# A block with linear attention and an expert layer: a deeper opening, and low halves by TensorE and ScalarE

## The chip, the cores and the metric

One Trainium2 chip, all 8 of its cores, one launch. The metric is the device time in microseconds of the slowest core. Each core has TensorE (PE), VectorE (DVE), ScalarE (ACT), GpSimd (POOL) and SyncE (SP), each with its own list of instructions; they meet only in semaphores.

## What is computed

The input x is 32 images of 64 x 64 positions with 128 channels, float32. The reference, cut to what matters:

```
x = x + attention(layernorm(x))
    q, k, v = split(xn @ w_qkv);  4 heads of 32
    q = softmax(q, over the 32 channels of a head) / sqrt(32)
    k = softmax(k, over the 4096 positions of an image)
    context = k^T (v / 4096)            # 32 x 32 a head, one per image
    out = layernorm((q @ context) @ w_out + b_out) * ln_scale
t = t + experts(layernorm(t))
    p = softmax(tn @ router_w + router_b); the top 2 of 8, weights normalised
    sum over the two of weight * (tn @ expert_w[e] + expert_b[e])
```

## The kernel before

**Tiling.** A core has 4 images. An image is 8 groups, a group 4 tiles of 128 positions (512 positions, 256 KB), so there are M = 32 groups. A step of a group is a function of `m`. Names: `xn1` the first normalised input, `x1h` and `x1l` the high and low float16 halves of it, turned (channels on partitions); `pk` the K product, `kmax` and `bound` its largest so far, `ket` its exponential, `ke` the same turned back, `csum` the image's context; `qe`, `qn`, `qt` the softmax of q, normalised, turned; `mix` the context with the output weights; `x2`, `xn2`, `x2h`, `x2l` the same for the second half; `px` the experts' products in three PSUM banks, `gate` their weights, `acc` and `prod` the sums.

**High and low halves.** Products want more than float16. Each operand is split into a high half (its float16) and a low half (the rest, as float16), and three matmuls take high x high, high x low, low x high. PE turns the group into bank `t0` (x1) or `t1` (x2), ACT copies it to float16 (line 473, 542), and DVE subtracts: `x1l = t0 - x1h` (line 844), `x2l = t1 - x2h` (line 924). PE may not use the halves, and the bank isn't free, until then.

**Order.** The program is software-pipelined by hand. `LAG` gives each step a distance: in slot `n` step `s` works on group `n - LAG[s]`. Within a slot each engine issues its steps in the order that the table `ORDER` gives for the phase of that slot, and skips those whose group doesn't exist. The engines take their lists strictly in order. Phases before: boot (slots 0 to 2), fill (3 to 8), ramp (9 to 12), main (13 to 32), drain (33 to 40), tail (from 41). x1 is normalised in slot m + 1, the experts run in slot m + 14. So slots 0 to 13 hold no expert work, 14 to 32 hold all of it, and from 33 on there is no x1 work. From group 20 on DVE weighs 16 products a group and not 12 (`ALL_ON_DVE`).

**Preparation.** Weights are scaled and split in the first slots. `prepare` runs such parts in given slots: the QKV weights in slot 0, `w_out` centred and the experts' last row subtracted (line 632, 1024 columns on POOL) in slot 4, and so on to slot 11. The QKV weights come by three DMAs on ACT's queue; x loads, and the other weights behind four of them, on SP's.

Of the kernel before, what the change touches and what calls it, by code (L numbers as in the profile page):

```python
# [36 lines left out]
EARLY_O, EARLY_K, EARLY_C = 4, 10, 7  # L37


WARM_UP = 16  # L40
# [11 lines left out]

ALL_ON_DVE = 20

# [3 lines left out]
        pe=("mixp qt o x1t experts.0.0 ket kt experts.0.1 experts.1.0 q ctx experts.1.1 prepare experts.2.0 experts.2.1 "  # L58
            "experts.3.0 experts.3.1 x2t cturn rout cv"),
        act=("cnt e2p hi2 kexp hi1 qtc e2 prod.0 rlog prod3 nmean prod.1 cn rexp prod.2 prepare ke shrink prod.3 qexp"),  # L60
        pool=("ysum xn2 gate gc gb xn1 qn y prepare sum3 gap pairs"),
        dve=("qsub x2.0 st1.0 x2.1 weigh.0.0 topi st3.0 weigh.0.1 weigh.0.2 mix st2.0 st1.1 lo1 oh weigh.0.3 weigh.1.0 "
            "prepare weigh.1.1 kmax weigh.1.2 x2.2 qmax weigh.1.3 r2 top bound weigh.2.0 st2.1 weigh.2.1 qsum finish.0 "
            "weigh.2.2 csum rk weigh.2.3 x2.3 st3.1 cm lo2 qr weigh.3.0 weigh.3.1 weigh.3.2 finish.1 weigh.3.3"),
    ),
    "fill": dict(
        pe=("experts.0.0 q experts.0.1 qt x1t experts.1.0 experts.1.1 o cv rout prepare experts.2.0 cturn experts.2.1 "
            "experts.3.0 x2t ket mixp kt ctx experts.3.1"),
# [939 lines left out]
```

## Time and profile before

| | |
|---|---|
| median of 3 runs | 435.96 us (435.29 to 436.15) |
| the profiled execution | 433.67 us; span of its slowest core 431.9 us |
| spans of the 8 cores | 428.3 to 431.9 us |
| mean granted clock of PE | 0.98 to 0.99 on all cores |
| busy | PE 394.7, DVE 400.3, ACT 334.1, POOL 356.4 us |

A row of windows says for a stretch how long each engine was busy in it. A row of the timeline is one instruction (or some of a kind): start and duration in us from the span's start, the engine, the line, what it writes and reads, and in brackets how long the engine stood idle before it and who released it. Times of PE overlap: a matmul's row is longer than the distance to the next.

### The profile page before, as it was taken

What the parts mean: (1) busy time and instruction counts of PE and PEld (TensorE: products, weight loads), DVE (VectorE), ACT (ScalarE), POOL (GpSimd) and SP (SyncE); (2) the same over time, 40 slices, a digit from 0 to 9 for tenths busy, and PEclk for the clock granted to TensorE, in tenths of its full rate; (3) what the DMA queues carried; (4) which work ended last, traced back from release to release, by engine and by line L of the source; (5) the groups of instructions that cost most, each with busy time, mean ns of one, the idle gap of its engine ahead of it and who ended that gap; (6) DMA issues with size and microseconds to landing.
All of it is one profiled execution on the core that took longest, in us unless ns stands there. A gap on an engine that the chain in (4) does not pass through costs nothing.

```text
span 431.9 us, 10963 instructions; the slowest of 8 cores (428.3 to 431.9 us)
## 1 busy us (share of the span) xinstructions
PE 394.7 (91%) x2714; PEld 258.4 (60%) x2714; DVE 400.3 (93%) x1530; ACT 334.1 (77%) x1064; POOL 356.4 (83%) x553
## 2 busy tenths in 40 slices
PE   6667688889999999999999999999999999999883
PEld 6445567666666666666667666666665555545421
DVE  2587869999999999999999999999999999999987
ACT  2446656569998899999988999999987666787873
POOL 6354626549999899999998999999889888788983
PEclk9689989999999999999999999999999999999999
DMA  7712101000111111111111011100000000010011
GB/s 188 117 40 61 50 24 49 27 2 2 51 50 52 49 50 52 49 50 52 49 50 38 14 52 50 52 24 27 25 27 27 26 26 27 28 46 28 27 49 49
DMA packets 12657, 18.92 MB, mean 44 GB/s; under 512 B 1459, under 2 KB 4531, under 8 KB 12596
## 3 DMA queue, kind: packets, MB, share of 16 engines
q1 hardware_dynamic: 12160, 18.04, 14.1%
q8 instruction: 23, 0.38, 0.3%
q14 instruction: 38, 0.31, 0.2%
q10 hardware_dynamic: 436, 0.20, 0.2%
HBM read 9.84 MB, written 8.39 MB: 42 GB/s over the span
## 4 chain that ended last, share of the span: by engine, by line
PE 62%; DVE 22%; issue 8%; POOL 3%; ACT 2%; DMA 1%; DVEq 0%; ACTq 0%; POOLq 0%
PE t L321 9%; PE px L442 9%; PE px L444 9%; PE px L443 9%; PE pq L404 9%; DVE acc L963 7%; PE t L367 5%; DVE st L811 3%; DVE x L837 2%; PE pk L353 1%; DMA wq<-in_L_conv_w_qkv 1%; PE pk L355 1%; PE pk L354 1%; DVE qsum L863 1%; DVE t L937 1%
## 5 line engine op out<-in xcount | busy, mean ns | idle before, releaser
L563 ACT ACTIVATE prod<-px,gate 128x128 f32<-128x128 f32 x512 | 148.5, 395 | 12.4 <-PE px L444 12.0
L963 DVE SCALAR_TENSOR_TENSOR acc<-px,gate,acc 128x128 f32<-128x128 f32 x324 | 109.7, 339 | 1.3
L442 PE MATMUL px<-we_h,x2h 128*128 128x512 f16 x256 | 96.9, 378 | 5.4 <-DVE acc L963 4.0
L444 PE MATMUL px<-we_h,x2l 128*128 128x512 f16 x256 | 96.9, 379 | 0.0
L443 PE MATMUL px<-we_l,x2h 128*128 128x512 f16 x256 | 96.9, 379 | 0.0
L702 POOL TENSOR_TENSOR prod<-prod 128x1280 f32<-128x1280 f32 (+1 forms) x31 | 84.0, 2711 | 3.7 <-ACT prod L563 3.5
L650 POOL TENSOR_SCALAR xn<-xa,nmean,rs 128x128 f32<-128x128 f32 x128 | 55.7, 450 | 25.8 <-ACT rs L523 25.7
L667 POOL TENSOR_SCALAR xn<-x,nmean,rs 128x128 f32<-128x128 f32 x128 | 55.4, 447 | 0.1
L404 PE MATMUL pq<-mix,qt 128*128 128x256 f32 x224 | 54.8, 387 | 0.5 <-DVE qe L855 0.2
L442 PEld LDWEIGHTS px<-we_h,x2h 128*128 128x128 f16 x256 | 24.8, 97 | 39.8 <-issue 31.2
L404 PEld LDWEIGHTS pq<-mix,qt 128*128 128x128 f32 x224 | 40.5, 189 | 9.5 <-issue 3.7
L710 POOL TENSOR_TENSOR prod<-prod 128x640 f32<-128x640 f32 (+1 forms) x31 | 44.9, 1449 | 0.7
L321 PE MATMUL t<-ident,xn 128*128 128x128 f32 x256 | 40.5, 282 | 4.3 <-POOL xn L650 3.2
L444 PEld LDWEIGHTS px<-we_h,x2l 128*128 128x128 f16 x256 | 24.9, 97 | 30.3
L657 POOL TENSOR_TENSOR qn<-qe,qr 128x512 f32<-128x512 f32 x32 | 33.5, 1047 | 10.2 <-DVE qr L869 10.2
L726 POOL TENSOR_TENSOR acc<-acc,prod 128x512 f32<-128x512 f32 x31 | 39.3, 1267 | 2.8 <-DVE acc L963 0.2
L963 DVE SCALAR_TENSOR_TENSOR acc<-px,gate,x 128x128 f32<-128x128 f32 x108 | 37.0, 343 | 3.1 <-PE px L444 2.1
L367 PE MATMUL t<-xn,ke 128*128 128x129 f32 x256 | 37.2, 290 | 0.2
L482 ACT ACTIVATE ket<-pk,bound,sigma 128x512 f32<-128x512 f32 x32 | 26.9, 841 | 13.3 <-DVE bound L886 11.7
L321 PEld LDWEIGHTS t<-ident,xn 128*128 128x128 f32 x256 | 29.8, 145 | 11.2 <-POOL xn L650 5.3
L367 PEld LDWEIGHTS t<-xn,ke 128*128 128x128 f32 x256 | 33.3, 199 | 3.5 <-ACT ke L494 1.9
L837 DVE SCALAR_TENSOR_TENSOR x<-pq,rs,xa 128x128 f32<-128x128 f32 x112 | 33.7, 338 | 0.0
(143 smaller groups left out, 944.5 us busy)
## 6 DMA issues: line engine op xcount, KB each, us to landing
xa<-in_x SPq DMA_DIRECT2D x32, 256.0 KB, 2.7
out<-acc SPq DMA_DIRECT2D x31, 256.0 KB, 2.0
prod<-in_L_ffn_expert_w SPq DMA_DIRECT2D x2, 512.0 KB, 9.0
out<-acc SPq DMA_DIRECT2D x2, 128.0 KB, 1.7
wq<-in_L_conv_w_qkv ACTq DMA_DIRECT2D x3, 64.0 KB, 4.1
wo<-in_L_conv_w_out SPq DMA_DIRECT2D x1, 64.0 KB, 8.5
bo<-in_L_conv_b_out SPq DMA_DIRECT2D x1, 64.0 KB, 8.6
ln_s<-in_L_conv_ln_scale SPq DMA_DIRECT2D x1, 64.0 KB, 9.6
```

Of the source, the lines that this page charges most:

```text
L321: last = nc.tensor.transpose(dst[:, tile_of(t)], src(t), ident[:, :])
L367: last = mm(ctx_ps(m), ke[:, m % 2, tile_of(t)], xn1[:, m % XN, t, :], start=(t == 0), stop=(t == T - 1))
L404: last = mm(attention_banks(m)[:, t * 2 * P:(t + 1) * 2 * P], qt[:, m % 2, tile_of(t)], mix[:, b % 2, :], start=True, stop=True)
L442: mm(bank, hi, we_h[:, w], start=True, stop=False)
L443: mm(bank, hi, we_l[:, w], start=False, stop=False)
L444: mm(bank, lo, we_h[:, w], start=False, stop=True).then_inc(S["exps" if half else "expv"], 1)
L563: last = af(prod[:, m % 2, e, tile_of(t)], unit_bank(m, 2 * t + 1)[:, e * P:(e + 1) * P], ACT.Copy, scale=gate[:, m % 2, t, HALF + e:HALF ...
L650: last = gp.tensor_scalar(xn1[:, m % XN, t, 0:P], xa[:, m % XA, tile_of(t)], nmean[:, n % 2, LN1 + t:LN1 + t + 1], rs[:, n % 2, LN1 + t:LN ...
L667: last = gp.tensor_scalar(xn2[:, m % 2, tile_of(t)], x2[:, m % X2, tile_of(t)], nmean[:, n % 2, LN2 + t:LN2 + t + 1], rs[:, n % 2, LN2 + t ...
L702: gp.tensor_tensor(prod[:, r, 0:2, groups], prod[:, r, 0:2, groups], prod[:, r, 2:4, groups], ALU.add).then_inc(S["pairs"], 1)
L710: gp.tensor_tensor(prod[:, r, 0, groups], prod[:, r, 0, groups], prod[:, r, 1, groups], ALU.add).then_inc(S["ysum"], 1)
L963: v.scalar_tensor_tensor(out=a, in0=unit_bank(m, 2 * t)[:, e * P:(e + 1) * P], scalar=gate[:, m % 2, t, e:e + 1], in1=x2[:, m % X2, tile_o ...
```

## The change

1. **One slot deeper.** The lags change: K product, `kmax` and `bound` one slot later after x1, and all that follows too (exponential and context at 3, attention at 11, x2 at 12, experts at 15, store at 17); x1 and q keep theirs. So seen from the experts, x1's and q's steps come one slot earlier, and slots 0 to 14 hold no expert work. For groups under 7 the K product alternates between two banks.
2. **Orders.** Each slot from 8 to 14 has an order of its own. Those of the other phases are rewritten as well.
3. **Low halves.** For x1 in groups 0 to 11 and x2 in groups 20 to 31, PE adds `-1 x high half` onto the turned group in its PSUM bank (one matmul of 512 columns with the constant `minus_i`), and ACT copies the bank to float16. DVE's subtraction is left out there. The turning matmuls of x1 and x2 are written as one accumulation group.
4. **Start.** One DMA for all QKV weights, the second x load waits for it, `w_out`, `b_out` and `ln_scale` come on ACT's queue, and their centring is in slot 0 on DVE, between the steps of the QKV split. 8 warm-up matmuls, not 16. POOL's work on the expert weights is cut into quarters; the subtraction lies in slots 2, 3, 3 and 4. The memsets of x2's bias rows lie in slots 5 to 8.
5. **Moments.** Logarithm, exponential and negation leave out columns that no group uses: in slots under 11 one logarithm, not two.

The core of the diff:

```
+WARM_UP = 8
+    st1=0, xn1=1, x1t=1, hi1=1, sub1=1, lo1=1, q=8, kt=2, qmax=8, ...
+    kmax=2, bound=2, kexp=3, ... ctx=3, csum=3, ... mixp=4, mix=4,
+    o=11, st3=11, x2=12, st2=12, xn2=13, ... experts=15, weigh=15, ...
+REST_ON_ACT = {1: (0, 12), 2: (20, 32)}
...
     "fill": dict(
+        pe=("cv ket x1t mixp cturn prepare kt sub1 ctx"),
+        act=("prepare kexp shrink cnt ke hi1 rlog cn nmean rexp lo1"),
+        pool=("xn1 prepare"),
+        dve=("mix st1.0 rk cm st1.1 prepare kmax bound lo1 csum"),
...
+        def k_bank(m):
+            return "pq" if m < EARLY_P and m % 2 else "pk"
...
             load(0)
+            sp.wait_ge(S["wq_in"], 16)
             load(1)
...
+            def remain_x1(m):
+                if not rest_on_act(1, m):
+                    return
+                pe.wait_ge(S["hi1"], m + 1)
+                mm(t0[:, :], minus_i[:, :], x1h[:, m % XH, :], start=False, stop=True, skip_group_check=True).then_inc(S["sub1"], 1)
...
+            def rest1(m):
+                act.wait_ge(S["sub1"], rests_before(1, m) + 1)
+                nc.scalar.copy(x1l[:, m % XH, :], t0[:, :]).then_inc(S["lo1"], 1)
...
             def split1(m):
+                if rest_on_act(1, m):
+                    return
```

What this does to the orders, at two places. First ACT in one slot of the opening (`ket` is K's exponential, `ke` the turned K, `lnv` to `rs` the scales of the next group). Before:

```order
L482 ACTIVATE ket<-pk,bound,sigma 128x512
L473 CAST x1h<-t 128x512
L516 ACTIVATE lnv<-st,eps 128x4
L517 ACTIVATE lnv<-st,eps 128x8
L530 ACTIVATE nmean<-st 128x12
L523 ACTIVATE rs<-lnv,ln_xs 128x12
L494 COPY ke<-px 128x512
L489 ACTIVATE shrink<-bound 128x1
```

And now:

```order
L562 ACTIVATE ket<-pq,bound,sigma 128x512
L569 ACTIVATE shrink<-bound 128x1
L574 COPY ke<-px 128x512
L547 CAST x1h<-t 128x512
L597 ACTIVATE lnv<-st,eps 128x4
L613 ACTIVATE nmean<-st 128x4
L606 ACTIVATE rs<-lnv,ln_xs 128x4
L553 CAST x1l<-t 128x512
```

One logarithm is gone, the turned K is copied ahead of the high half, and the low half x1l ends the slot.

Second, a slot of the drain. PE from the turning of x2 on (`t<-ident,xn`), before:

```order
L321 MATMUL t<-ident,xn 128x128 x4
L442 MATMUL px<-we_h,x2h 128x512
L443 MATMUL px<-we_l,x2h 128x512
L444 MATMUL px<-we_h,x2l 128x512
L442 MATMUL px<-we_h,x2h 128x512
L443 MATMUL px<-we_l,x2h 128x512
L444 MATMUL px<-we_h,x2l 128x512
L404 MATMUL pq<-mix,qt 128x256 x4
```

And now:

```order
L378 MATMUL t<-ident,xn 128x128 x4
L514 MATMUL px<-we_h,x2h 128x512
L515 MATMUL px<-we_l,x2h 128x512
L516 MATMUL px<-we_h,x2l 128x512
L514 MATMUL px<-we_h,x2h 128x512
L515 MATMUL px<-we_l,x2h 128x512
L516 MATMUL px<-we_h,x2l 128x512
L482 MATMUL t<-x2h,minus_i 128x512
```

The matmul with `minus_i` stands behind two expert units and ahead of the next. ACT in such a slot, before (from the copy of `qt`):

```order
L535 COPY qt<-t 128x512
L554 ACTIVATE e2p<-e,sigma 128x4
L563 ACTIVATE prod<-px,gate 128x128 x4
L477 ACTIVATE qe<-qe,zero_col,sigma 128x512
L563 ACTIVATE prod<-px,gate 128x128 x4
L542 CAST x2h<-t 127x512
L516 ACTIVATE lnv<-st,eps 128x4
L517 ACTIVATE lnv<-st,eps 128x8
L563 ACTIVATE prod<-px,gate 128x128 x4
L530 ACTIVATE nmean<-st 128x12
L523 ACTIVATE rs<-lnv,ln_xs 128x12
L563 ACTIVATE prod<-px,gate 128x128 x4
```

And now (from the last products of a slot):

```order
L652 ACTIVATE prod<-px,gate 128x128 x4
L625 CAST x2h<-t 127x512
L557 ACTIVATE qe<-qe,zero_col,sigma 128x512
L643 ACTIVATE e2p<-e,sigma 128x4
L631 CAST x2l<-t 127x512
L652 ACTIVATE prod<-px,gate 128x128 x8
L613 ACTIVATE nmean<-st 128x8
L599 ACTIVATE lnv<-st,eps 128x8
L606 ACTIVATE rs<-lnv,ln_xs 128x8
L652 ACTIVATE prod<-px,gate 128x128 x4
L637 ACTIVATE e<-gap,zero_col,sigma 128x4
L618 COPY qt<-t 128x512
```

The low half x2l stands three instructions behind the high half, and ahead of eight products.

## Rows read from the trace of the kernel before

**Rows 1.** The page's first line.
```profile
span 431.9 us, 10963 instructions; the slowest of 8 cores (428.3 to 431.9 us)
```

**Rows 2.** Windows, slots 22, 25, 33, 37, 40, 41, 43: stretch, length, busy by engine, clock.
```profile
181.10:192.50 11.40, 11.40 (x86) 7.72 (x84) 11.40 (x46) 10.35 (x35) 11.27 (x18) 1.00 0.15 48
215.30:227.10 11.80, 11.80 (x88) 8.05 (x86) 11.12 (x46) 10.52 (x36) 11.67 (x19) 1.00 0.15 47
307.10:317.90 10.80, 10.75 (x81) 7.46 (x80) 10.01 (x40) 9.49 (x33) 8.14 (x11) 1.00 0.08 27
348.70:358.90 10.20, 9.66 (x65) 5.37 (x65) 10.15 (x45) 7.41 (x26) 8.45 (x13) 1.00 0.07 27
379.30:388.50 9.20, 8.74 (x54) 4.86 (x54) 9.18 (x45) 7.39 (x26) 8.61 (x13) 1.00 0.06 21
388.50:397.00 8.50, 8.50 (x52) 4.76 (x52) 8.43 (x42) 6.28 (x23) 7.68 (x11) 1.00 0.03 11
404.70:411.90 7.20, 6.34 (x41) 2.78 (x39) 6.62 (x32) 5.85 (x20) 7.20 (x12) 1.00 0.10 36
```

**Rows 3.** Windows, the opening: slots 0 to 1, 3, 4, 7, 10 to 13.
```profile
0.00:12.79 12.79, 7.83 (x41) 7.10 (x42) 4.02 (x13) 4.03 (x11) 7.33 (x22) 1.00 0.79 162
17.14:22.49 5.35, 4.34 (x20) 3.49 (x21) 2.56 (x6) 2.77 (x9) 1.73 (x5) 0.66 0.43 134
22.49:28.66 6.17, 3.32 (x20) 2.25 (x21) 4.91 (x8) 2.65 (x9) 4.20 (x7) 0.92 0.14 42
37.52:41.58 4.06, 3.12 (x21) 2.16 (x22) 3.63 (x9) 2.64 (x9) 1.73 (x5) 1.00 0.27 67
52.80:63.30 10.50, 8.34 (x47) 6.56 (x47) 5.93 (x16) 4.83 (x13) 2.77 (x6) 0.84 0.08 25
63.30:70.12 6.82, 5.82 (x46) 4.70 (x45) 6.50 (x19) 5.02 (x13) 5.04 (x7) 1.00 0.14 38
70.12:78.32 8.20, 6.69 (x61) 5.25 (x60) 7.86 (x32) 4.67 (x12) 4.65 (x11) 1.00 0.13 35
78.32:87.31 8.99, 7.14 (x63) 5.63 (x62) 8.99 (x35) 5.51 (x14) 5.35 (x14) 1.00 0.10 30
```

**Rows 4.** Timeline, slot 7: start, duration, engine, line, output, input.
```profile
37.52 1.73 POOL L650 TENSOR_SCALAR xn<-xa,nmean,rs 128x128 f32<-128x128 f32 x4 [2.17 <-ACT rs L523]
...
39.30 0.66 PE L321 MATMUL t<-ident,xn 128*128 128x128 f32 x4
...
39.50 0.78 ACT L482 ACTIVATE ket<-pk,bound,sigma 128x512 f32<-128x512 f32 x1 [1.42 <-DVE bound L886]
...
40.17 0.58 ACT L473 CAST x1h<-t 128x512 f16<-128x512 f32 x1
...
41.17 0.30 ACT L523 ACTIVATE rs<-lnv,ln_xs 128x12 f32<-128x12 f32 x1
```

**Rows 5.** Timeline, DVE, the first wait for weights.
```profile
7.73 0.55 DVE L742 TENSOR_REDUCE wmax<-wq 128x1 f32<-128x384 f32 x1 [2.61 <-DMA wq<-in_L_conv_w_qkv]
```

**Rows 6.** Timeline, PE, the first expert matmul.
```profile
88.94 0.38 PE L442 MATMUL px<-we_h,x2h 128*128 128x512 f16 x1 [0.54 <-DVE x L837]
```

**Rows 7.** Timeline, a drain slot, the split of x2.
```profile
344.56 0.60 ACT L542 CAST x2h<-t 127x512 f16<-127x512 f32 x1
...
345.37 0.68 DVE L924 TENSOR_TENSOR x2l<-t,x2h 127x512 f16<-127x512 f32 x1
...
345.96 0.34 DVE L963 SCALAR_TENSOR_TENSOR acc<-px,gate,acc 128x128 f32<-128x128 f32 x1
```

**Rows 8.** Timeline, PE, two matmuls of 512 columns.
```profile
97.90 0.38 PE L353 MATMUL pk<-x1h,wq_h 128*128 128x512 f16 x1
...
98.11 0.38 PE L354 MATMUL pk<-x1h,wq_l 128*128 128x512 f16 x1
```

**Rows 9.** Timeline, slot 4, DVE beside POOL.
```profile
24.06 2.48 DVE L886 SCALAR_TENSOR_TENSOR bound<-kmax,sigma,bound 128x1 f32<-128x1 f32 x1
...
24.18 2.34 POOL L632 TENSOR_TENSOR prod<-prod 128x1024 f32<-128x1024 f32 x1
```

More of the change, by code:

```diff
@@ L49, with rest_on_act, rests_before @@
 )
-PREPARE = dict(fold=4, cast=5, largest=6, top=7, scale=8, raw=9, high=10, mix=9, low=11, use=11)
+PREPARE = dict(rows=(5, 6, 7, 8), wo=1, fold=(2, 3, 3, 4), cast=5, largest=6, top=7, scale=8, raw=9, high=10, mix=9, low=11, use=12)
 ALL_ON_DVE = 20
+REST_ON_ACT = {1: (0, 12), 2: (20, 32)}
+def rest_on_act(which, m):
+    first, end = REST_ON_ACT[which]
+    return first <= m < end
+def rests_before(which, m):
+    first, end = REST_ON_ACT[which]
+    return min(max(m, first), end) - first
 ORDER = {
@@ L57 @@
     "boot": dict(
[L58 to L64, printed above, removed]
+        pe=("x1t kt sub1 prepare"),
@@ L65 @@
+        act=("rlog hi1 rexp prepare nmean lo1"),
+        pool=("xn1 prepare"),
+        dve=("st1.0 st1.1 kmax prepare lo1 bound"),
     ),
     "fill": dict(
[L67 to L70 removed]
@@ L83 @@
+    "r14": dict(
+        pe=("q cv qt sub2 sub1 kt prepare x2t cturn x1t o mixp ket rout ctx"),
+        act=("kexp qexp qtc e2p cn lo1 hi2 cnt hi1 ke rlog shrink lo2 rexp e2 prepare nmean"),
+        pool=("qn xn2 prepare xn1 gb gc gap gate"),
+        dve=("st1.0 x2.0 x2.1 st1.1 x2.2 qmax x2.3 qsum st2.0 cm kmax mix lo2 lo1 st2.1 rk bound st3.0 st3.1 top prepare "
+            "r2 qsub qr topi csum oh"),
     ),
     "main": dict(
-        pe=("qt experts.0.0 x1t experts.0.1 experts.1.0 q x2t mixp experts.1.1 experts.2.0 ket o rout ctx experts.2.1 kt "
-            "experts.3.0 cturn experts.3.1 prepare cv"),
@@ L322, in turn, with turn_open @@
                 last.then_inc(signal, 1)
+            def turn_open(dst, src, signal):
+                for t in range(T):
+                    last = mm(dst[:, tile_of(t)], src(t), ident[:, :], start=(t == 0), stop=(t == T - 1), is_transpose=True, skip_group_check=True)
+                last.then_inc(signal, 1)
             def turn_x1(m):
@@ L542, in split2, with rest2 @@
                 nc.scalar.copy(x2h[0:P - 1, m % 4, :], t1[0:P - 1, :]).then_inc(S["hi2"], 1)
+            def rest2(m):
+                if not rest_on_act(2, m):
+                    return
+                act.wait_ge(S["sub2"], rests_before(2, m) + 1)
+                nc.scalar.copy(x2l[0:P - 1, m % 4, :], t1[0:P - 1, :]).then_inc(S["lo2"], 1)
             def exp_gap(m):
```

244 lines of the change are left out of this document (150 added, 94 removed).

## The prediction

> **What bounds it now.** I read the span first (431.94 us of a profiled execution of 433.67; 1.7 us lie around it) [rows 1], then busy time slot by slot. From slot 14 to slot 32 the kernel is in one rhythm: a slot of 11.4 us in which PE is busy 11.40, DVE 11.40 and POOL 11.27 [rows 2]. Nothing in it waits for long; PE and DVE are both full, ACT has 1.05 us free. When no x1 work is left, a slot takes 10.2 us with DVE at 10.15, PE at 9.66, POOL at 8.45 and ACT at 7.41 [rows 2]: there DVE is the bound, and alone. At the very end POOL is: 7.20 of 7.20 [rows 2]. The opening is another matter. The first expert matmul starts at 88.94 [rows 6], and in the slots before it (I count a slot from the start of POOL's x1 normalisation, so slot 2 starts at 12.79 and slot 14 at 87.31) no engine is over nine tenths busy until the last three of them [rows 3]. So there are two stretches to gain in: some 89 us bound by waiting, and eight or so slots bound by DVE. In the middle a change of this kind gains nothing.
>
> **The opening's loop.** In slot 7, POOL normalises 1.73 us from 37.52, PE turns x1 from 39.30 (0.66), ACT copies the high half from 40.17, held back 0.2 by the exponential in front of it (0.78 from 39.50), and ends the next scales at 41.47 [rows 4]; at 41.58 POOL starts the next [rows 3]. 4.06 us, a chain and not a load: 1.73, 0.66 and 1.30 with 0.4 of hand-overs and holding back. The change leaves this chain in place, with one logarithm (0.20) less: 1.73 + 0.66 + 1.10 and 0.2 of hand-overs are 3.7 us. It takes something else away: the second chain (K product, largest, bound, exponential, turning) is now spread over two slots and two PSUM banks, so it can't stretch a slot. That one had its part in the 5.35 us of slot 3 [rows 3]. But ACT's own row grows by a low-half copy (0.60 us for a copy of that size [rows 7], about 0.5 before the next may start), and it waits for PE twice, for the turned K and for the low half: exponential 0.7, PE's turning 0.7, turned-K copy 0.5, high copy 0.5, scales 0.6, low copy with its wait 0.7 make 3.7 as well. I take 3.8 a slot.
>
> **Opening, summed.** The first long wait is DVE's for the QKV weights, until 7.73 after 2.61 idle [rows 5]; now the second x load stands behind them, and two memsets of x2's bias rows leave POOL's start for later slots. But x1's second statistics now stand behind the weight preparation on DVE, and that also waits for three more loads. I take slot 2 at 10.5 instead of 12.79, 2.3 us earlier (from nothing, if the extra loads come late, to 3.5). Slots 2 to 7: 3.5, 3.9 and four of 3.8 are 22.6. PE's clock was at 0.66 in slot 3 [rows 3], and half the warm-up matmuls are gone, so I add 2 us for PE's pieces of the loop at the low level: slot 8 starts at 35 (before: 41.58). Slots 8 to 14 by their own loads: 4.3, 4.8, 6.3, 6.5 (the end of the first image's context chain, in a slot that took 10.5 us before [rows 3], is now split over two), 6.4 (as the 6.8 us slot of before, less one DVE split), 8.2 and 9.0 (as the last two of before, since DVE's load in them is nearly the same). That is 45.5, so slot 15 starts at 80.5, and the first expert matmul at about 81.5 instead of 88.9: **7.4 us**. Bounds: 76 if the slots to 11 run at their engines' loads, 89 if the added slot simply costs another 6.8 and slots 8 to 10 don't shrink.
>
> **The middle.** Relative to the experts, only x1's and q's steps move ahead, by one slot; K, context, attention and x2 keep their distance. Eighteen full slots follow, at 11.4 as before, since PE's load there is unchanged. No gain, and no loss if the new order packs as well.
>
> **The drain.** In the twelve slots from the one in which group 18's experts run, the x2 split leaves DVE. It took 0.68 us, and the next DVE instruction started 0.59 after its start [rows 7]. PE gets one more 512-column matmul, 0.21 start to start [rows 8]; ACT one more copy of about 0.5, which in a slot with 7.41 of 10.2 busy has room. Slot by slot, counting the last x1 and q steps that now fall one slot earlier: group 18 gains 0.2; group 19 (PE 10.75 of 10.8 [rows 2]) loses 0.2; groups 20 to 24 gain 0.6 each less 0.1 for coupling, 2.6; group 25, without q's maximum and subtraction, falls from 10.2 to POOL's floor (8.61 busy [rows 2]), 1.5; group 26 is held at that floor too, 0.6; group 27 (PE 8.50 of 8.50 [rows 2]) gains its turned q less the new matmul, 0.2; group 28, 0.1; groups 29 to 31 nothing, as POOL is full there and the end is a chain of weighings. Sum **5.0 us**. Bounds: 0 if the waiting copy on ACT holds up as much, and 7.0 for twelve times 0.59.
>
> **One stall apart.** A bound of one column took 2.48 us from 24.06, beside a POOL subtraction of 2.34 us that started at 24.18 [rows 9]. The change cuts that subtraction into four. Slot 4 took 6.17 us with this stall in it [rows 3]; the 3.8 us that I took for its like holds no such stall. The Trainium skill (SBUF — State Buffer, Who interferes with whom) states that a VectorE instruction with two SBUF inputs and a GpSimd one that reads SBUF take a shared port for the whole instruction, and the other is blocked; the row agrees. By that rule cutting in four need not save the stall, as four stalls of up to 0.6 us add to the same; the opening would then gain 2.3 us less, 5.1. I keep the sum, because four bounds would each have to meet a quarter.
>
> **Sum.** 7.4 + 5.0 = 12.4 us. 431.9 − 12.4 = 419.5 in the span, 421.3 with what lies around it. That execution was 2.3 us under the median of 435.96, so the median after should be 435.96 − 12.4 = **423.5 us**.
>
> **Rivals.**
> A, the above: 423.5, own range 418 to 428. Chance 0.62.
> B, the opening hardly shortens: the loop of 4.06 us was near the floor already, and the last slots, with DVE at 6.50, 7.86 and 8.99 [rows 3], come back one more time. Speaks for it: the added slot is a dense one. Against it: slots 3, 4 and 10 took 5.35, 6.17 and 10.5 us, above any engine's load. The opening gains 0.5 to 2, the drain 5: 429.5. Chance 0.13.
> C, the drain gains nothing: ACT stands in order, so the products behind the low copy wait until PE has reached its new matmul, which stands behind two expert units; those units wait for the products. For it: PE, ACT and DVE share three banks there. Against: ACT has 2.8 us free per slot. 435.96 − 7.4 = 428.5. Chance 0.08.
> D, slower: the new order of the full slots packs less well. Both PE and DVE are at 11.40 of 11.40, so each gap on either lengthens the slot. Eighteen slots: at 0.7 us apiece the whole 12.4 is gone, at 1.0 it is 435.96 − 12.4 + 18 = 441.5. For it: the slot from 215.3, which has one image's context work more, took 11.8 with PE busy throughout [rows 2], so there is no slack to take anything up. Against: the loads don't change, and the order before filled PE without a gap. Chance 0.08.
> E, no change: the same mechanism at about 0.7, or the opening and the drain both at their lower bounds: 436. Chance 0.03.
> F, more: opening at 76, drain at 7: 435.96 − 12.9 − 7 = 416. Chance 0.06.
>
> A time within 0.2 per cent can't be told from no change here. Faster takes A, B, C and F: 0.89; same 0.03; slower 0.08. The range for 8 in 10 leaves out the far end of F, and D: 415 to 431.
>
> **What would show it.** In the profile after: first expert matmul near 81.5 (right from 78 to 85); x1 normalisations 3.8 us apart in slots 3 to 7, each released by ACT; slot 8 from 35. Full slots of 11.4 with PE full. In the drain, slots of 9.6 to 9.7 with DVE still fullest and no ACT copy x2l waiting long for PE; groups 25 and 26 near 8.6 with POOL full. It would be wrong if PE's granted clock stays at the low level until slot 8 or later (each PE piece of the loop doubles, about 1.1 us a slot), if full slots show gaps on PE, or if the drain's slots stay at 10.2 with DVE idle before its first weighing.

## The result, and the profile after

The changed kernel takes 444.03 us (443.21 to 445.01, four runs) beside 435.62 (435.17 to 436.15) of the kernel before on the same chip: a ratio of 1.0193, with a 95% interval of 1.0162 to 1.0225. It is slower by some 8.4 us, where 423.5 was forecast. In a few executions the cores of one die show a lower granted clock and the kernel takes up to 13 per cent longer; the ratios leave these out, the medians do not. The profiled execution took 443.21 us; its first line answers to [rows 1]:

```profile
span 441.2 us, 10981 instructions; the slowest of 8 cores (438.0 to 441.2 us)
```

The windows of its slots, with the columns of [rows 2] and [rows 3]: the opening up to the start of slot 2, slots 4, 7, 10 and 12, one full slot, group 19's, and a slot of the drain.

```profile
0.00:18.38 18.38, 6.26 (x24) 4.89 (x24) 5.37 (x22) 3.66 (x9) 4.56 (x21) 1.00 0.75 137
27.63:31.90 4.27, 3.54 (x26) 2.70 (x25) 2.49 (x6) 3.25 (x9) 2.62 (x6) 1.00 0.23 61
39.54:43.25 3.71, 3.10 (x24) 2.28 (x23) 2.41 (x8) 3.10 (x9) 2.66 (x6) 1.00 0.18 64
51.53:58.91 7.38, 5.26 (x41) 3.68 (x40) 4.92 (x13) 6.26 (x17) 3.79 (x7) 1.00 0.16 38
65.63:73.80 8.17, 7.35 (x60) 5.71 (x58) 7.83 (x23) 6.08 (x14) 4.50 (x10) 1.00 0.14 36
198.63:210.56 11.93, 11.83 (x85) 7.64 (x84) 11.89 (x47) 10.48 (x35) 11.31 (x18) 1.00 0.14 46
318.01:328.80 10.79, 10.79 (x81) 7.40 (x80) 9.72 (x42) 9.71 (x32) 10.10 (x14) 1.00 0.08 27
359.09:369.14 10.05, 9.66 (x67) 5.55 (x65) 9.85 (x42) 7.86 (x26) 8.40 (x12) 1.00 0.07 26
```

Slot 2 starts at 18.38 and not at 12.79. From slot 5 on (31.90) the x1 loop runs as foreseen, 3.71 us in slot 7 against 4.06 before, and slot 10 takes 7.38 where it took 10.50 [rows 3]. Up to slot 4 TensorE is slow: its matmuls of 512 columns take 0.63 us in slot 3, which takes 5.26 us, and 0.38 from 30.43 on, though the column of the granted clock reads 1.00 there (window of slot 3, then PE's timeline):

```profile
22.37:27.63 5.26, 3.84 (x14) 2.31 (x13) 1.58 (x4) 3.21 (x8) 3.10 (x7) 1.00 0.15 50
```
```profile
26.59 0.63 PE L410 MATMUL pq<-x1h,wq_l 128*128 128x512 f16 x1
...
30.65 0.38 PE L410 MATMUL pk<-x1h,wq_l 128*128 128x512 f16 x1
```

A full slot now takes 11.93 us instead of 11.40, with DVE busy 11.89 of it. The drain's slot fell by 0.15 only, from 10.20 to 10.05, with DVE at 9.85. The first expert matmul, which answers to [rows 6], on PE's timeline:

```profile
90.61 0.38 PE L514 MATMUL px<-we_h,x2h 128*128 128x512 f16 x1 [1.71 <-DVE x L935]
```

Three differences add up to the whole. I mark the kernel's stretches by the first expert matmul of group 0, of group 18, and the end: 88.94, 296.20 and 431.94 before; 90.61, 306.69 and 441.17 after. The opening lost 1.7 us, the middle 8.8, and the last stretch gained 1.3; together the 9.2 us that the span grew.

**The start.** DVE's timeline around the preparation of the QKV weights, which answers to [rows 5]:

```profile
5.29 0.54 DVE L840 TENSOR_REDUCE wmax<-wq 128x1 f32<-128x384 f32 x1
11.45 0.29 DVE L842 TENSOR_REDUCE mean_w<-wo 128x1 f32<-128x128 f32 x1 [5.62 <-DMA ln_s<-in_L_conv_ln_scale]
```

And the issues of the three loads that this instruction needs (queue, kilobytes, microseconds from issue to landing):

```profile
wo<-in_L_conv_w_out ACTq DMA_DIRECT2D x1, 64.0 KB, 3.6
bo<-in_L_conv_b_out ACTq DMA_DIRECT2D x1, 64.0 KB, 6.3
ln_s<-in_L_conv_ln_scale ACTq DMA_DIRECT2D x1, 64.0 KB, 9.2
```

The QKV weights are there by 5.29, earlier than before (7.73 [rows 5]). But the new preparation sums the output weights for their centring between the QKV weights' maximum and its further steps, and the last of the three 64 KB loads issued behind the QKV weights lands 9.2 us after its issue. DVE stands 5.62 us, and with it the split of the QKV weights and the first normalisation, which starts at 14.10 instead of 6.78.

**The full slots.** DVE and POOL at the end of the slot from 198.63 (timeline: start, duration):

```profile
210.14 1.05 POOL L755 TENSOR_TENSOR qn<-qe,qr 128x512 f32<-128x512 f32 x1
...
210.39 0.20 DVE L1045 TENSOR_TENSOR oh<-expert_no,t 128x64 f32<-128x64 f32 x1
...
210.51 0.69 DVE L986 SCALAR_TENSOR_TENSOR bound<-kmax,sigma,bound 128x1 f32<-128x1 f32 x1
```

The bound, an instruction of one column, takes 0.69 us and ends at 211.20, with the end of POOL's normalisation of q at 211.19. That product reads two tensors in SBUF, and so does the bound. In the kernel before, the bound met a quarter of x1's normalisation and took 0.34 (POOL's row holds three quarters of 0.45 us each, the second of which ends with the bound):

```profile
191.24 1.30 POOL L650 TENSOR_SCALAR xn<-xa,nmean,rs 128x128 f32<-128x128 f32 x3
...
191.79 0.34 DVE L886 SCALAR_TENSOR_TENSOR bound<-kmax,sigma,bound 128x1 f32<-128x1 f32 x1
```

The Trainium skill (SBUF — State Buffer, Who interferes with whom) states that a VectorE instruction with two SBUF inputs and a GpSimd one that reads SBUF need the same port pair, and that the one issued second is blocked until the first has finished. The trace agrees: the bound starts 0.37 us behind and ends with the other. The order of the two doesn't come out of every row, though: in [rows 9] the bound starts 0.12 us ahead of the subtraction, and it is still the bound that stands.

The same trace holds a comparison. In the first group of an image the bound is a multiplication with only one input in SBUF (line 983). Beside the same product of POOL it takes 0.21 us and not 0.69:

```profile
137.53 1.05 POOL L755 TENSOR_TENSOR qn<-qe,qr 128x512 f32<-128x512 f32 x1
...
137.96 0.21 DVE L983 TENSOR_SCALAR bound<-kmax,sigma 128x1 f32<-128x1 f32 x1
```

The one-hot of the experts, `oh` at 210.39 above, whose second input lies in PSUM, isn't held either (0.20).

VectorE is idle in neither kernel's full slot, so the distances from one start to the next add up to the slot. Of the 0.54 us the bound has 0.36 (0.62 to the next start, where it was 0.26), the twelve weighings have 0.13 (3.21 against 3.08), attention's two statistics 0.10, and the rest is 0.05 shorter.

**The drain.** A slot's timeline of after, from the copy of x2's high half to the next slot's scales:

```profile
363.49 0.59 ACT L625 CAST x2h<-t 127x512 f16<-127x512 f32 x1 [0.85 <-PE t L378]
...
364.59 0.38 PE L482 MATMUL t<-x2h,minus_i 128*128 128x512 f16 x1
...
365.00 0.58 ACT L631 CAST x2l<-t 127x512 f16<-127x512 f32 x1
...
366.03 1.97 PE L468 MATMUL pq<-mix,qt 128*128 128x256 f32 x8
...
368.05 0.76 DVE L909 BATCH_NORM_STATS2 st<-pq 128x6 f32<-128x256 f32 x2
...
368.89 0.21 ACT L613 ACTIVATE nmean<-st 128x8 f32<-128x8 f32 x1 [1.23 <-issue]
```

The low copy starts at 365.00, 0.92 us after the high one's end, as the matmul with the negative identity stands behind two expert units on PE. The router waits for the low half, and behind it on PE stands the attention of a later group (`pq<-mix,qt`), then follow its statistics on DVE and the scales on ACT. VectorE has less work than before, 9.85 us, and still the slot takes 10.05. The split's 0.60 us are gone from its row, but the sixteen weighings, as long as before by themselves, now lie 0.46 us further apart in all.

### The profile page after: what moved, and what is told of

The parts are those of the page before. It is cut to its first block, busy times and chain, and to the rows that moved or that the text cites. A ratio compares the mean times of both kernels' runs of the same rounds, so it can differ in the third digit from the quotient of the medians.

```text
span 441.2 us, 10981 instructions; the slowest of 8 cores (438.0 to 441.2 us)
## 1 busy us (share of the span) xinstructions
PE 400.5 (91%) x2722; PEld 255.4 (58%) x2722; DVE 394.5 (89%) x1506; ACT 346.9 (79%) x1069; POOL 359.2 (81%) x569
## 4 chain that ended last, share of the span: by engine, by line
PE 71%; DVE 15%; issue 6%; ACT 3%; DMA 2%; POOL 2%; ACTq 0%; DVEq 0%; POOLq 0%
PE pq L468 12%; PE px L514 11%; PE px L516 9%; PE px L515 9%; DVE acc L1065 6%; PE t L378 6%; PE t L423 5%; PE t L372 5%; DMA ln_s<-in_L_conv_ln_scale 2%; DVE x L935 2%; DVE st L909 2%; PE pq L395 1%; POOL xn L748 1%; PE pq L397 1%; PE pq L396 1%
## 5 line engine op out<-in xcount | busy, mean ns | idle before, releaser
L652 ACT ACTIVATE prod<-px,gate 128x128 f32<-128x128 f32 x512 | 143.6, 385 | 10.3 <-PE px L516 7.7
L516 PEld LDWEIGHTS px<-we_h,x2l 128*128 128x128 f16 x256 | 24.9, 97 | 30.3
L378 PEld LDWEIGHTS t<-ident,xn 128*128 128x128 f32 x256 | 30.8, 145 | 12.7 <-POOL xn L748 6.9
L423 PE MATMUL t<-xn,ke 128*128 128x129 f32 x256 | 34.2, 276 | 1.9 <-ACT ke L574 1.2
L515 PEld LDWEIGHTS px<-we_l,x2h 128*128 128x128 f16 x256 | 24.9, 97 | 11.1
```

The source lines that it names most:

```text
L378: last = mm(dst[:, tile_of(t)], src(t), ident[:, :], start=(t == 0), stop=(t == T - 1), is_transpose=True, skip_group_check=True)
L423: last = mm(ctx_ps(m), ke[:, m % 2, tile_of(t)], xn1[:, m % XN, t, :], start=(t == 0), stop=(t == T - 1))
L515: mm(bank, hi, we_l[:, w], start=False, stop=False)
L516: mm(bank, lo, we_h[:, w], start=False, stop=True).then_inc(S["exps" if half else "expv"], 1)
L652: last = af(prod[:, m % 2, e, tile_of(t)], unit_bank(m, 2 * t + 1)[:, e * P:(e + 1) * P], ACT.Copy, scale=gate[:, m % 2, t, HALF + e:HALF ...
```

## The experiments

Each kernel is the changed one with an edit; some stand on an earlier experiment, as named. Times are medians with the ratio to the kernel before, which ran beside it on the same chip; the medians of before were 435.47 us for the first four, 434.25 for the next four, 435.80 for the four after them and 434.11 for the last two.

**1. The centring moved to slot 3.** The sums, subtraction and scaling of `wo` and `bo` go from the first preparation into `scale_wo`, and that to slot 3:

```diff
-PREPARE = dict(..., wo=1, fold=(2, 3, 3, 4), ...)
+PREPARE = dict(..., wo=3, fold=(2, 3, 3, 4), ...)
```

> The changed kernel, with the centring of w_out and b_out (and with it DVE's wait for the loads of w_out, b_out and ln_scale) moved from slot 0, inside the QKV split, to slot 3. Theory 1 (this wait is what makes the opening late: DVE idle 5.62 us before 11.45 for ln_scale): the first x1 normalisation starts near 8.3 instead of 14.1, slot 2 near 12, and nothing takes the wait's place: first expert matmul near 84.5, time 437.5 to 438.5. Theory 2 (another load is next: POOL's first quarter of the expert weights' subtraction is in slot 2 and its loads land 9 to 10 us after issues at 9.0 and 9.96): POOL stands still in slot 2 until 19 or 20, its x1 normalisation of slot 3 starts near 20.7 and not 22.4, gain 1.5 to 2 us: 442. I hold theory 2 for the likelier.

Measured 444.41 us, 1.0211 (1.0164 to 1.0258), no faster than the changed kernel. The first wait is gone: slot 1 starts at 7.84 instead of 14.10. Then POOL waits, for the expert weights that it folds in slot 2 (POOL's timeline; in brackets the idle time ahead and what ended it):

```profile
21.47 0.84 POOL L725 TENSOR_TENSOR prod<-prod 128x256 f32<-128x256 f32 x1 [5.47 <-DMA wr_last<-in_L_ffn_router_w]
```

Slot 3 starts at 22.29, when it did before the edit (22.37). The first expert matmul came at 89.98, 0.6 us earlier. One wait was taken away and the next stood behind it, as the second theory had it; its gain of 2 us in the whole did not come.

**2. The folding late as well.**

```diff
-PREPARE = dict(..., wo=3, fold=(2, 3, 3, 4), ...)
+PREPARE = dict(..., wo=3, fold=(4, 4, 4, 4), ...)
```

> As the first (centring in slot 3), and POOL's four quarters of the subtraction all in slot 4. Theory 1 and theory 2 agree here: both waits are gone, slot 2 starts near 12 and slots follow by 3.8 to 4.3: first expert matmul near 84, time 437 to 438. If it stays above 441, the opening is bound by something else (the clock at its low level to 30 us, or the x1 chain itself).

Measured 441.55 us, 1.0146 (1.0108 to 1.0183), where both theories had 437 to 438. The first expert matmul is at 89.08. Slot 3 starts 3 us earlier, at 19.29. Now the second load of x is late (DVE's timeline):

```profile
13.28 0.43 DVE L909 BATCH_NORM_STATS2 st<-xa 128x6 f32<-128x256 f32 x1 [4.88 <-DMA xa<-in_x]
```

The three loads for the centring and those of the expert weights are under way beside it; experiment 6 tells which of them matter.

**3. The full slots in the order of before.** All four rows of "main" as before; `sub2` and `lo2`, which groups 20 and later need, are put in at places without work for other groups.

```diff
     "main": dict(
-        pe=("experts.0.0 x1t sub1 qt experts.0.1 q experts.1.0 prepare ket ...
+        pe=("qt experts.0.0 x1t experts.0.1 experts.1.0 q x2t mixp ...
-        pool=("xn1 qn prepare xn2 gb pairs gc ysum sum3 gate gap y"),
+        pool=("qn prepare xn1 xn2 gb pairs gc ysum gate sum3 y gap"),
```

> The changed kernel with the order table of the main phase taken from the kernel before (all four engines), the new low-half steps put in where the last main slot needs them; lags, opening and drain stay as changed. Theory 1 (the full slots are 11.93 and not 11.39 us because of the new order alone; DVE's bound of 0.69 beside POOL's qn of 1.05 is 0.35 of it): full slots back at 11.4, eighteen times 0.54 = 9.7 us less, time 434 to 435, and bound at 0.34. Theory 2 (the deeper lags or the turning as one accumulation group cost it, whatever the order): full slots stay at 11.8 to 11.9, time 443 to 444.

Measured 435.77 us, 1.0017 (0.9996 to 1.0038). Full slots take 11.39 us, and the bound (DVE's timeline):

```profile
193.42 0.34 DVE L985 SCALAR_TENSOR_TENSOR bound<-kmax,sigma,bound 128x1 f32<-128x1 f32 x1
```

The first expert matmul is at 90.39, as in the changed kernel. So the order of the full slots costs some 7.7 us by the two ratios (1.0193 and 1.0017), and 8.8 by the traces from group 0 to group 18 (207.3 us against 216.1); all the rest of the change together is worth nothing, as it stands.

**4. Attention ahead of the router in the drain.**

```diff
-            "rout o cturn experts.3.0 experts.3.1 cv"),
+            "o rout cturn experts.3.0 experts.3.1 cv"),
```

> The changed kernel with one pair of PE's steps swapped in the drain's order: attention ahead of routing, so that it doesn't stand behind the matmul that waits for ScalarE's low half. Theory 1 (the drain's 10.05 us is a closed chain: q, turned x2, high half, low half on ACT, routing, attention, statistics, scales, x2, q): attention starts about 0.4 us earlier, slots of 9.6 to 9.7, and over some eight slots 2.5 to 3.5 us less: 440.5 to 441.5. Theory 2 (the drain is bound by PE's waits for banks, or by POOL's x2 normalisation that stands behind the scales anyway): slots stay at 10.0, time within 0.5 of 444.

Measured 453.92 us, 1.0433 (1.0395 to 1.0470): slots of 11.24 instead of 10.05. The opposite of the theory. DVE has the maxima of the router's result ahead of the attention's statistics, and now stands for them (DVE's timeline):

```profile
374.89 0.25 DVE L1033 MAX8 top<-t 128x8 f32<-128x8 f32 x2 [1.30 <-PE t L492]
```

An order that is better for one engine alone is worse where another's row expects the old one.

**5. The bound ahead of the reciprocal, so that it no longer meets q's normalisation.**

```diff
-            "weigh.2.2 rk topi weigh.2.3 qr kmax weigh.3.0 oh bound weigh.3.1 finish.1 ..."
+            "weigh.2.2 rk topi weigh.2.3 kmax weigh.3.0 oh bound qr weigh.3.1 finish.1 ..."
```

> The changed kernel with one step moved in DVE's order of the main phase: the reciprocal qr, which releases POOL's qn, behind the bound and not ahead of the largest of K. All else as changed. Theory 1 (in the full slots DVE's bound stands still beside POOL's qn, 0.69 us instead of 0.34, as both want the same SBUF port, and DVE is full): bound falls to 0.22 to 0.34, full slots from 11.93 to about 11.6, 18 times 0.35 = 6 us less, 437.5 to 438.5. Theory 2 (the lost 0.54 us are PE's gaps of 0.66 a slot, from waits for banks and halves; DVE only follows): bound is short but slots stay at 11.9, time 443.5 to 444.5, or more, since qn comes later and the turned q with it.

Measured 443.31 us, 1.0207 (1.0169 to 1.0245). The port's wait is gone (DVE's timeline), and the slots are 11.73, not 11.4:

```profile
198.08 0.22 DVE L986 SCALAR_TENSOR_TENSOR bound<-kmax,sigma,bound 128x1 f32<-128x1 f32 x1
```

Taking 0.47 us off the bound shortened the slot by 0.20; as much again went to the twelve weighings, 3.40 us from start to start and not 3.21. Then POOL waits for the reciprocal that was moved behind it (0.36 us), and q's turning on PE comes late (POOL's and PE's timelines):

```profile
198.55 1.05 POOL L755 TENSOR_TENSOR qn<-qe,qr 128x512 f32<-128x512 f32 x1 [0.36 <-DVE qr L969]
...
199.65 0.55 PE L372 MATMUL t<-ident,qn 128*128 128x128 f32 x3 [0.17 <-POOL qn L755]
```

What seventeen slots gave, 2.6 us by the trace, three slots where the order begins and ends lost again (13.05, 12.13 and 11.55 where the changed kernel has 11.48, 11.32 and 10.79: 3.1 us). So the port is part of the loss and not all of it. This run gives it 0.2 us a slot, but the edit also makes POOL late, so that is no clean price; the 0.35 by which the bound grew is an upper estimate.

**6. A better start, on the third experiment's kernel.** The three loads go to SyncE's queue behind the expert weights, the centring to slot 4, and the folding too.

```diff
-            act.dma_start(wo[:, 0:P], w_out).then_inc(S["wo_in"], 16)
...
+            sp.dma_start(wo[:, 0:P], w_out).then_inc(S["wo_in"], 16)
...
-PREPARE = dict(..., wo=1, fold=(2, 3, 3, 4), ...)
+PREPARE = dict(..., wo=4, fold=(4, 4, 4, 4), ...)
```

> The kernel with the main order of before (435.8), and its start mended: the loads of w_out, b_out and ln_scale on SP's queue behind the expert weights, as before; their centring and the whole subtraction on POOL in slot 4. The second x load still waits for the QKV weights. Theory 1 (the two broadcast loads of b_out and ln_scale in front of the x loads are what delays them: 4.88 us of DVE waiting for the second x load in the run with only the centring late): the second x load lands near 8 to 9, slot 2 starts near 11.5 and not 18.2, first expert matmul at 84 to 85, time 429.5 to 430.5. Theory 2 (the second x load is late because it is issued only at 4.5, behind the QKV weights, and then shares with two more x loads): it lands at 11 to 12, slot 2 near 14.5, first expert at 87 to 88, time 432.5 to 433.5.

Measured 431.97 us, 0.9945 (0.9931 to 0.9958): faster than before. Slots 1, 2 and 3 start at 8.22, 12.30 and 16.28. VectorE's second statistics no longer wait for x (they start at 8.36, where they waited 4.88 us until 13.28 in experiment 2), so it was the three loads ahead of them that held x up:

```profile
8.36 1.42 DVE L908 BATCH_NORM_STATS2 st<-xa 128x6 f32<-128x256 f32 x4
```

On x the first theory is right. But the first expert matmul only comes at 88.80, later than both theories had it, as slot 5 takes 6.84 us. Its window and the timeline there:

```profile
26.18:33.02 6.84, 3.61 (x16) 2.51 (x15) 3.59 (x10) 2.79 (x8) 2.87 (x7) 0.66 0.10 39
```

```profile
23.25 2.79 POOL L724 TENSOR_TENSOR prod<-prod 128x256 f32<-128x256 f32 x4
...
24.87 1.22 DVE L858 TENSOR_SCALAR mean_w<-mean_w 128x2 f32<-128x2 f32 x1
...
28.00 0.69 DVE L973 TENSOR_REDUCE kmax<-pk 128x1 f32<-128x512 f32 x1
...
28.98 0.78 ACT L561 ACTIVATE ket<-pk,bound,sigma 128x512 f32<-128x512 f32 x1 [2.67 <-DVE bound L985]
```

Beside POOL's folding, DVE's centring is held (1.22 us for two columns), and the K maximum of the slot stands behind all eight of its instructions, and ACT's exponential 2.67 us behind that. TensorE then stands idle too (3.23 us up to 29.81), and its granted clock over the slot is 0.66, so for part of it at the lower of the two levels, 1.2 and 2.4 GHz.

**7. x2's low copy straight behind the high one**, on the third experiment's kernel.

```diff
-  pe  x2t experts.1.1 experts.2.0 sub2 ctx ...
+  pe  x2t experts.1.1 sub2 experts.2.0 ctx ...
-  act hi2 ke qexp shrink e2p lo2 cn ...
+  act hi2 lo2 ke qexp shrink e2p cn ...
```

> The kernel with the main order of before (435.8), and in the drain's order the low half of x2 at once: PE's matmul with the negative identity behind one expert unit and not two, ACT's copy straight behind the high half and not behind the exponential of q and the gates' sum. Theory 1 (the drain's slot of 10.05 us is a closed chain through this copy: high half, low half, routing, attention, statistics, scales, x2, q, turned x2): the copy comes 0.5 to 0.6 us sooner, slots of 9.5 to 9.6, over eight slots 3 to 4 us less: 432 to 433. Theory 2 (the chain has its slack elsewhere, DVE or banks bind): slots stay near 10.0, time 435.3 to 436.

Measured 437.66 us, 1.0071 (1.0045 to 1.0097), above both theories: drain slots of 10.22, not 9.6. ACT now stands 0.48 us in each slot ahead of the low copy, and the products, which free the banks that PE needs, come that much later.

**8. x2's low halves on VectorE again**, on the third experiment's kernel, with the drain and the tail in the order of before.

```diff
-REST_ON_ACT = {1: (0, 12), 2: (20, 32)}
+REST_ON_ACT = {1: (0, 12), 2: (32, 32)}
```

> The kernel with the main order of before (435.8), with the low halves of x2 all on DVE and drain and tail in the order of before; so the low halves of x2 on PE and ACT are taken out alone, with their order. Theory 1 (they and their order gained the 1 to 1.5 us that the drain shows, 10.05 against 10.2 a slot): slots back at 10.2, time 436.5 to 437.5. Theory 2 (they gained nothing beyond what one slot less of q work gives): 435.3 to 436.

Measured 434.34 us, 1.0000 (0.9980 to 1.0021), against 1.0017 with the change's drain: the intervals overlap. (The time is below both theories, but so was the kernel before beside it, 434.25; the ratios are what compares.) Drain slots are 10.2 again, but the passage into them is shorter (group 18's slot 10.57 us, group 19's 10.72, where the third experiment's kernel has 10.79 and 10.94); from group 18 to the end it took 133.9 us against 134.1.

**9. x1's low halves on VectorE again**, on the third experiment's kernel. In slot 9 the step is put behind x1's statistics; elsewhere it has the change's place.

```diff
-REST_ON_ACT = {1: (0, 12), 2: (20, 32)}
+REST_ON_ACT = {1: (0, 0), 2: (20, 32)}
```

> The changed kernel with the earlier order of the full slots (that run took 435.77 us, first expert matmul 90.39), and in it one part of the change undone alone: the low halves of x1 of the first 12 groups are made on VectorE again (lo1), no negative identity for them, nothing for ScalarE to copy. Theory 1 (the prediction's step, that taking 0.5 to 0.6 us a slot off VectorE pays in the opening): the x1 loop grows from 3.7 to 3.9 us a slot back to 4.1 to 4.5, VectorE's busy share in slots 5 to 8 rises above the others, first expert matmul 92 or later, time 437 to 439. Theory 2 (what bounds the x1 loop there is the chain turn, split, K matmuls, bound, exp, and VectorE has room): the loop stays at 3.7 to 3.9, first expert matmul within 0.5 us of 90.4, time 435.3 to 436.3; the deeper opening then pays by its order alone.

Measured 440.73 us, 1.0120 (1.0090 to 1.0149). The windows of slots 7, 10 and 11:

```profile
39.80:43.50 3.70, 2.66 (x22) 2.12 (x20) 2.90 (x9) 2.56 (x7) 2.65 (x6) 1.00 0.27 74
52.98:62.92 9.94, 4.88 (x42) 3.73 (x41) 7.69 (x19) 5.70 (x15) 3.82 (x6) 1.00 0.10 26
62.92:70.96 8.04, 8.04 (x56) 6.93 (x57) 5.80 (x15) 3.96 (x11) 5.42 (x11) 0.79 0.12 35
```

Slot 7 takes the same 3.70 us, as the second theory has it. But slot 10 takes 9.94 instead of 7.38, and the first expert matmul comes at 96.5 instead of 90.39. DVE waits twice in that stretch for ACT's high half, with the sums and maxima of q and K behind it in its row (below), and PE, busy 4.88 us of slot 10, has a granted clock of 0.79 in slot 11, between the levels of 1.2 and 2.4 GHz, and is busy 8.04 us where it was busy 6.55 in the changed kernel:

```profile
52.55 0.69 DVE L943 TENSOR_TENSOR x1l<-t,x1h 128x512 f16<-128x512 f32 x1 [1.87 <-ACT x1h L546]
...
57.83 0.69 DVE L943 TENSOR_TENSOR x1l<-t,x1h 128x512 f16<-128x512 f32 x1 [1.66 <-ACT x1h L546]
```

This is what the move of x1's low halves is for in the deeper opening: 4.5 us by the two ratios (1.0120 and 1.0017). Neither theory had this reason. VectorE is not full there (2.90 of 3.70 us in slot 7, 7.69 of 9.94 in slot 10); what counts is that its row stands for the high half. It is one placement, written for the order with the step on ACT; a better place on VectorE was not tried.

**10 and 11. One or two rows of the full slots as before, on the changed kernel.** In 10 GpSimd's row alone, in 11 VectorE's and ScalarE's.

```diff
-        pool=("xn1 qn prepare xn2 gb pairs gc ysum sum3 gate gap y"),
+        pool=("qn prepare xn1 xn2 gb pairs gc ysum gate sum3 y gap"),
```

> The changed kernel as it is (444.03 us, full slots 11.93), with GpSimd's row of the full slots alone as before: q's normalisation first, then x1's. The rows of TensorE, ScalarE and VectorE stay the changed ones. Theory 1 (the full slots lose their 0.54 us by the row of GpSimd, which lays q's normalisation beside the bound on VectorE and late on the chain): the bound's instruction falls from 0.69 to 0.2 to 0.35 us, full slots 11.4 to 11.6, time 435.5 to 438.5. Theory 2 (the rows of VectorE, ScalarE and TensorE carry the loss; GpSimd's is a symptom): the bound may fall, the slots stay at 11.8 to 12.0, time 443 to 445.

> The changed kernel as it is, with the rows of VectorE and ScalarE of the full slots as before; TensorE's and GpSimd's stay the changed ones. Theory 1 (GpSimd's row carries the loss): the slots stay near 11.9 or grow, time 442 to 447. Theory 2 (the rows of VectorE and ScalarE carry it): full slots 11.4 to 11.6, time 435.5 to 438.5. If both this run and the one with GpSimd's row alone stay at 11.7 and more, the loss lies in how the four rows fit together, not in one of them.

Measured 462.90 us, 1.0634 (1.0602 to 1.0666), with slots of 13.02; and 497.38 us, 1.1399 (1.1350 to 1.1447), with slots of 14.38. No theory had such times; what came is the last sentence of experiment 11's expectation, that the loss lies in how the four rows fit together. In 10 the bound still took 0.56. In 11 it took 0.22, and the slots were the longest of all.

**12. The start spread out**, on experiment 6's kernel.

```diff
-PREPARE = dict(..., wo=4, fold=(4, 4, 4, 4), ...)
+PREPARE = dict(..., wo=4, fold=(3, 4, 4, 4), ...)
     "fill": dict(
-        dve=("mix st1.0 rk cm st1.1 prepare kmax bound lo1 csum"),
+        dve=("mix st1.0 rk cm st1.1 kmax bound prepare lo1 csum"),
```

> The fastest version so far (earlier order of the full slots, the three weight loads behind the expert weights on SyncE's queue, the centring of the output weights in slot 4, the folding in slot 4: 431.97 us, where slots 4 and 5 started 4.6 and 6.8 us apart) with two edits: VectorE does the centring behind the K maximum and the bound of its slot and not ahead of them, and GpSimd's folding is spread over slots 3 and 4. Theory 1 (what was left of the opening's loss was the bound queued behind the centring, 4 us in the row): slot 5 takes 4.3 to 5.0 us and not 6.8, first expert matmul 86.5 to 87.5, time 429.5 to 431. Theory 2 (the slots from 8 on, 45 us of them, are bounded by QKV and attention work and by the Q halves that start a fixed way behind; time won in slot 5 is waited out later): first expert matmul 88.3 to 89.0, time 431.5 to 432.5.

Measured 429.80 us, 0.9867 (0.9837 to 0.9896), a lead of some 6 us over the kernel before and 14 over the changed one. Slot 5's window and the first expert matmul:

```profile
26.16:30.95 4.79, 3.73 (x27) 2.73 (x25) 4.58 (x16) 3.28 (x9) 2.76 (x6) 1.00 0.17 56
```
```profile
85.78 0.38 PE L516 MATMUL px<-we_h,x2h 128*128 128x512 f16 x1 [0.24 <-DVE x L934]
```

Slot 5 takes 4.79 us, with the granted clock at 1.00 and not 0.66, and what was won there is still there 55 us later: 3.0 us at the first expert matmul. The first theory holds, and the matmul comes 0.7 us earlier still than it had. The two edits were not tried apart.

**13. GpSimd's order of the change in the fastest kernel.**

```diff
-        pool=("qn prepare xn1 xn2 gb pairs gc ysum gate sum3 y gap"),
+        pool=("xn1 qn prepare xn2 gb pairs gc ysum gate sum3 y gap"),
```

> The fastest version so far (429.80 us, full slots 11.41 with the earlier order, in which the bound's instruction takes 0.34), with one edit: GpSimd's row of the full slots lays x1's normalisation ahead of q's, as the changed kernel does; the rows of the other three engines stay. Theory 1 (that order alone lays q's normalisation beside the bound and costs the 0.54 us a slot): the bound rises to about 0.7, full slots 11.8 to 12.0, time 437 to 440. Theory 2 (an order of one engine that does not fit the other three holds them in a chain, whatever the bound does, as with the two mixed orders before: 13.0 and 14.4 us): full slots 12.5 or more, time over 449. Theory 3 (GpSimd's order is harmless by itself): 11.4, time 429.3 to 430.5.

Measured 452.87 us, 1.0420 (1.0387 to 1.0454), slots of 12.66: the second theory. The timeline of one slot, POOL and PE:

```profile
201.66 1.75 POOL L747 TENSOR_SCALAR xn<-xa,nmean,rs 128x128 f32<-128x128 f32 x4 [0.62 <-ACT rs L605]
...
203.37 1.05 POOL L754 TENSOR_TENSOR qn<-qe,qr 128x512 f32<-128x512 f32 x1
...
204.47 0.66 PE L374 MATMUL t<-ident,qn 128*128 128x128 f32 x4 [1.09 <-POOL qn L754]
```

POOL waits for x1's scales, then q's normalisation waits for x1's 1.75 us, then PE, whose row begins a slot with the turning of q, stands 1.09 us with all the expert units behind it. The bound took 0.41 and decides nothing here.

**14. The fastest kernel with x2's low halves on VectorE** and the drain of before: the edit of experiment 8 on experiment 12's kernel.

> The fastest version so far (429.80 us), with the low halves of x2 made on VectorE in all groups, without the negative identity, and with the earlier orders of the drain and the tail. On the slower start that edit moved 435.77 us to 434.34. Theory 1 (the low halves of x2 on ScalarE and the drain's new orders are worth nothing): 428.3 to 430.2 us, drain slots 10.2 instead of 10.05 and a shorter passage before them. Theory 2 (they are worth the 0.15 us a slot that the trace shows, and the difference before was chance): 430.8 to 432.

Measured 429.16 us, 0.9877 (0.9846 to 0.9909), beside 0.9867 for experiment 12's: no difference that can be told. From group 18 to the end 133.9 us against 134.2.

## Why the prediction was wrong

**The opening's slots: right in their sum, in part by luck.** The x1 loop was put at 3.8 us and took 3.71 to 3.93 in slots 5 to 7. Slots 2 to 7 were put at 24.5 and took 24.9, slots 8 to 14 at 45.5 and took 45.7. From slot 2 to the first expert matmul that is 72.2 us (18.38 to 90.61) where the forecast had 71.0, and 76.2 before. The 2 us added for a slow TensorE came as well: slots 2 to 4 took 13.5 us and not the 11.2 put down without it, with matmuls of 0.63 us. But the single slots behind them were off both ways: slot 8 took 2.65 for 4.3, slot 12 8.17 for 6.4, slot 14 7.04 for 9.0. That these cancel is luck. The low halves of x1 are needed for it as the orders stand: without them on ScalarE the kernel takes 4.5 us more (experiment 9). One reading was wrong without changing a term: VectorE was over nine tenths busy before slot 11 too, 6.28 of 6.82 us in slot 9 (45.98 to 52.80).

**"I take slot 2 at 10.5": wrong, outside its own bounds.** It was 18.38, 7.9 us later. The prediction named the risk (the weight preparation "also waits for three more loads") and then priced it at no more than losing the 2.3 us of gain. The step that failed is that bound: it took no landing time for these loads, though they were issued behind the QKV weights, while x's loads and the expert weights kept the DMA engines busy (0.75 of the time up to slot 2), and did not count that the waiting instruction has the rest of the QKV preparation queued behind it. Taking away that wait, and then the folding's and the centring's hold on slots 2 to 5, gives 4.8 us at the first expert matmul (90.61 to 85.78). Even then slot 2 starts at 12.69, not 10.5: the first normalisation starts at 8.62 and a slot there takes 4.1. So of the 7.4 us the best start found has 3.2 (85.78 against 88.94).

**"The middle. No gain, and no loss if the new order packs as well": wrong, the largest miss.** The condition did not hold: 0.54 us in most of the 18 slots, 8.8 us together. Rival D named just this, with a chance of 0.08 and a price of 0.7 to 1.0 a slot; the place was right and the slope near it. The prediction's reason against D, that the loads do not change, is what failed. DVE and PE carry the same instructions, but an instruction on VectorE does not last the same beside another neighbour on GpSimd: 0.34 us grew to 0.69 at one place. It has 0.36 of the 0.54 in VectorE's row, and taking it away gave back 0.20. The rule of the Trainium skill that the prediction weighed for slot 4 alone (SBUF — State Buffer, Who interferes with whom: of two such instructions the second one issued is blocked) bore on the full slots too, where x1's and q's normalisation changed places; the bound's end at 211.20 beside 211.19 agrees with it, and so does the 0.21 of the bound with one input. The remainder lies in the weighings (0.13) and attention's statistics (0.10), which stand further apart. What they wait for stays open: experiments 10, 11 and 13 can't tell, as each mixture of rows has longer slots (12.7 to 14.4 us) than either whole order. Experiment 3 shows that the order as a whole is the cause.

**"The drain, 5.0": wrong, 1.3.** It subtracted 0.59 us from slots of 10.2 because DVE was full at 10.15 of them. DVE did get less work, but the slots gave 0.15 each: the step that failed is that a slot shrinks by what its fullest engine is relieved of. The weighings moved apart by 0.46 of the 0.60 instead. What holds it at 10.05 is by the timeline the ring from the low half over router, attention, statistics and scales to the next x2; both attempts to shorten it by order (experiments 4 and 7) made it longer, so it is read and not shown. Rival C had the right outcome, nothing from the drain, and, by experiment 7, the right mechanism for one variant (ACT stands before the low copy and the products behind it). Even the 1.3 is not the low halves' doing: with them back on VectorE the stretch is as short or shorter (133.9 against 134.1 us, 133.9 against 134.2). Group 25's slot alone gave 1.0 (10.20 to 9.19), in which, as the prediction says, q's steps have ended a slot earlier; it is 9.19 and 9.18 in experiments 8 and 14 too. That part of the prediction was right, at 1.0 for 1.5. (Its five slots at 0.6 less 0.1 are 2.5, not 2.6.)

**The sum.** Forecast −7.4, 0 and −5.0; measured +1.7, +8.8 and −1.3. The gap of the changed kernel to the forecast is 20.5 us: the start 7.9 and the opening's slots 1.2, the middle 8.8, the drain 3.7, which is 21.7 before rounding, less 1.2: the median of before was 0.3 lower beside the changed kernel than in the forecast, and the median of the changed kernel lies 2.9 us above its profiled span where that of before lies 3.7 above.

**The stall apart.** Cutting the folding in four did take the 2.48 us stall away (the bounds of the opening take 0.19 to 0.34 us); the sum kept that, rightly.

## What to carry to other kernels

Where two engines are full, a new order is no free part of a change: price it by which instruction will run beside which on the shared port, and by where a ring through several engines closes; then test the order on its own, all rows at once, as one or two rows moved alone can cost more than four times what is at stake (2.4 us a slot in experiment 11, beside 0.54). Before a wait is moved ahead in a row, give the transfer behind it a landing time from the issue rows, and count everything queued behind it. Work taken off an engine pays by the wait that goes with it, and not by the engine's busy share: 4.5 us in the opening, where VectorE wasn't full but stood for ScalarE, and nothing in the drain, where it was full.

## What the runs showed of the hardware

A one-column instruction with two inputs in SBUF on VectorE took 0.19 to 0.22 us alone (at 86.50 and 65.00 in the changed kernel), 0.34 beside a normalisation in quarters, and 0.69 beside a product of 1.05 us on GpSimd, whose end it met; with one input in SBUF it took 0.21 beside that product. A two-column multiplication with a constant, one input, took 1.22 us in experiment 6, to 26.09, beside GpSimd's subtractions, which ended at 26.04; it took 0.15 in the changed kernel, at 12.04, with GpSimd idle. Loads of 64 KB issued one behind another beside x and the QKV weights landed 3.6, 6.3 and 9.2 us after issue, and with them out of the way the second load of x was no longer waited for.
